# Left score products two pairs later, and one ScalarE copy ahead of e's high part at each chunk's start

### What does this kernel compute?

```python
sum_adj = adj @ x
attn_a = sigmoid(concat([sum_adj, x], 1) @ Wa.T + ba)
attn_b = sigmoid(concat([sum_adj, x], 1) @ Wb.T + bb)
h = x @ W_sa
s_left, s_right = h @ a_sa[0, :256], h @ a_sa[0, 256:]
scores = s_left[:, None] + s_right[None, :]
e = where(adj != 0, exp(-leaky_relu(scores, 0.01)), 0)
attn = e / (sum(e, axis=1, keepdims=True) + 1e-5)
x_a = attn @ h
x_b = adj @ (x @ W_gcnb) + b_gcnb
out = layernorm(x + sigmoid(attn_a * x_a + attn_b * x_b))
```

### Which lines change?

Three things are moved, nothing is added or left out. VectorE does the left products of groups 1, 2 and 3 at pairs 3, 5 and 7 instead of 1, 3 and 5, and the low part of the bias at pair 6 instead of 4. TensorE's spreads go from pairs 2, 4, 6 to 3, 5, 7, and ScalarE's `row_of_w` of groups 1, 2, 3 from pairs 5, 7, 8 to 6, 8, 9 (with `u_col`). At the first pair of chunks 1, 2 and 3 ScalarE copies the second pair's `a_t` before e's high part of the first pair, instead of at the start of the second.

```diff
                 sum_e_high(k)
                 sum_e_low(k)
-                if k in (2, 4, 6):
+                if k in (3, 5, 7):
                     spread_s_left(k // 2)
...
                 if k >= 2:
-                    copy_adj(k)
+                    if not (c and at == 1):
+                        copy_adj(k)
                     if k in (2, 4, 6):
                         exps(k // 2)
                     scale_adj(k)
+                if c and at == 0:
+                    copy_adj(k + 1)
                 if c and at == 1:
                     high_sums(c - 1, E0)
...
-                if k in (5, 7):
-                    row_of_w((k - 3) // 2)
+                if k in (6, 8):
+                    row_of_w(k // 2 - 2)
                 high_e(k)
...
-                if k == CPAIRS:
+                if k == CPAIRS + 1:
                     row_of_w(3)
...
-                if k in (1, 3, 5):
-                    dots(0, k // 2 + 1)
-                if k == 4:
+                if k in (3, 5, 7):
+                    dots(0, k // 2)
+                if k == 6:
                     low_bias()
```

### What does the profiler show before the change?

One profiled execution on the slowest core, in us unless ns is written; L12 is line 12 of the kernel. 1 busy time (PEld: TensorE's weight loads), 2 busy tenths in 40 slices (PEclk: granted clock), 3 DMA queues, 4 the chain that ended last, 5 costly groups with the idle time before them and its releaser, 6 DMA issues.

```text
span 218.0 us, 3496 instructions
## 1 busy us (share of the span) xinstructions
PE 202.5 (93%) x1166; PEld 165.0 (76%) x1166; DVE 160.2 (73%) x396; ACT 145.9 (67%) x262; POOL 52.2 (24%) x77
## 2 busy tenths in 40 slices
PE   6699799999999999999999899999999899999950
PEld 3577588787878888888787688887797788887850
DVE  2649999867696776777766787777766787958672
ACT  2397769687866858577953859578953849484453
POOL 3511111111002423231112323231122323222141
PEclk9999999999999999999999999999999999999995
DMA  5989999999816979495515969745008264555102
GB/s 167 295 301 372 344 278 295 311 311 296 234 51 204 281 145 283 95 270 124 184 36 214 270 145 255 157 97 99 0 29 277 44 119 88 107 114 96 48 0 96
DMA packets 19827, 38.89 MB, mean 178 GB/s; under 512 B 2017, under 2 KB 8033, under 8 KB 19810
## 3 DMA queue, kind: packets, MB, share of 16 engines
q0 software_dynamic: 4608, 16.78, 35.3%
q1 hardware_dynamic: 15202, 21.90, 29.5%
HBM read 19.80 MB, written 2.10 MB: 100 GB/s over the span
## 4 chain that ended last, share of the span: by engine, by line
PE 41%; DVE 26%; issue 15%; ACT 15%; POOL 1%; DMA 1%; POOLq 0%; DVEq 0%; ACTq 0%
PE acc L352 11%; PE acc L368 10%; DVE e_t L642 7%; ACT a_t L479 5%; PE acc L376 5%; PE post_bank L396 5%; ACT aq_t L487 4%; PE tp_bank L337 3%; DVE early L625 3%; DVE e_lo L650 3%; ACT e_hi L494 2%; DVE t_lo L667 2%; DVE gate_products L694 2%; DVE den_parts L656 2%; DVE x_parts L673 1%
## 5 line engine op out<-in xcount | busy, mean ns | idle before, releaser
L352 PE MATMUL acc<-a_t,x_parts 128*128 128x512 f32 x256 | 64.9, 395 | 3.1 <-ACT a_t L479 3.0
L368 PE MATMUL acc<-e_hi,x_parts 128*128 128x512 f32 x256 | 66.6, 402 | 0.0
L642 DVE SCALAR_TENSOR_TENSOR e_t<-w_row,p_col,aq_t 128x512 f32<-128x512 f32 x64 | 45.2, 747 | 22.0 <-ACT aq_t L487 20.3
L352 PEld LDWEIGHTS acc<-a_t,x_parts 128*128 128x128 f32 x256 | 46.8, 189 | 14.3 <-ACT a_t L479 2.0
L368 PEld LDWEIGHTS acc<-e_hi,x_parts 128*128 128x128 f32 x256 | 45.8, 188 | 8.4
L494 ACT ACTIVATE e_hi<-e_t 128x1024 fp32r<-128x1024 f32 x32 | 34.0, 1063 | 22.4 <-DVE e_t L642 21.8
L650 DVE TENSOR_TENSOR e_lo<-e_t,e_hi 128x1024 fp32r<-128x1024 f32 x32 | 39.1, 1221 | 9.2 <-ACT e_hi L494 9.0
L487 ACT ACTIVATE aq_t<-tp_bank,q_col 128x512 f32<-128x512 bf16 x64 | 40.8, 699 | 0.1
L479 ACT ACTIVATE a_t<-tp_bank 128x512 fp32r<-128x512 bf16 x64 | 34.6, 595 | 3.0 <-PE tp_bank L337 2.5
L376 PE MATMUL acc<-e_lo,x_parts 128*128 128x512 f32 x128 | 34.5, 391 | 0.0
L892 POOL DMA_DIRECT2D den_parts<-e_t x24 | 20.9, 870 | 36.4 <-DVE e_t L642 25.1
(11 more groups left out here) (92 smaller groups left out, 179.4 us busy)
## 6 DMA issues: line engine op xcount, KB each, us to landing
den_parts<-e_t POOLq DMA_DIRECT2D x32, 512.0 KB, 5.1
raw<-in_adj_dram SPq DMA_DIRECT2D x15, 1024.0 KB, 11.1
x_sb<-in_x_dram SPq DMA_DIRECT2D x4, 512.0 KB, 9.7
out_dram<-y_out SPq DMA_DIRECT2D x12, 128.0 KB, 1.7
raw<-in_adj_dram SPq DMA_DIRECT2D x2, 512.0 KB, 7.6
out_dram<-raw SPq DMA_DIRECT2D x4, 128.0 KB, 1.7
w_raw<-in_L_gnn_W_sa_dram SPq DMA_DIRECT2D x1, 256.0 KB, 2.8
w_raw<-in_L_gnn_W_gcnb_dram SPq DMA_DIRECT2D x1, 256.0 KB, 10.4
```

What stands on the lines that cost most here:

```text
L352: mm = nc.tensor.matmul(acc[A0 + h][:, :], x_parts[:, part, t, h * P:(h + 1) * P], a_t[:, u % A_SLOTS, :], start=(t == 0 and part == HI), ...
L368: nc.tensor.matmul(acc[E0 + h][:, :], x_parts[:, part, t, h * P:(h + 1) * P], e_hi[:, k % E_PAIRS, i, :], start=(t == 0 and part == HI), s ...
L642: nc.vector.scalar_tensor_tensor(out=e_t[:, k % E_PAIRS, i, :], in0=w_row[:, c, :], scalar=p_col[:, u % T:u % T + 1], in1=aq_t[:, u % AQ_S ...
```

### How long did it take before?

| | |
|---|---|
| time, median of 3 | 220.06 us (219.11 to 220.08) |
| profiled execution, its own time | 219.87 us |
| its span | 218.0 us |
| TensorE products busy | 202.5 us (93%) |
| VectorE busy | 160.2 us (73%) |
| ScalarE busy | 145.9 us (67%) |
| GpSimd busy | 52.2 us (24%) |

### What happened to the run time?

The kernel now needs 1.5% more time.

The changed kernel took 223.15 us (median of six runs, 223.05 to 223.24) against 220.07 us (219.11 to 220.27): ratio 1.015, 95% interval 1.0136 to 1.0165 (the two medians alone give 1.014). That is +3.1 us where 1.2 us less was forecast, and outside the range of 217.7 to 220.2 us; a time slower by over 0.5% had been given a chance of 0.07.

What follows compares the result with a forecast made beforehand. The prediction took TensorE to bound the middle of the kernel, so that only what lies on one of its waits counts. It summed 220.06 - 1.0 + 0.4 - 0.5 to 218.9 us, with a range of 217.7 to 220.2 us.

Steps and rivals of the forecast that it cites:

- TensorE's largest wait for a copy of the adjacency, 1.61 us at pair 3, shrinks when the products ahead of e go: -1.0 us: At pair 3: without four left products ahead, e, its high part, the copy and TensorE come 1.0 us earlier.
- The products spill over at pair 7: +0.4 us: At pair 7: products and clip take 1.55 us against VectorE's idle 1.13 us, delaying the first sums' low parts, +0.4 us.
- The copy of 1.07 us falls into ScalarE's idle 0.96 us before e's high part, at a cost of 0.1 us: Before e's high part of pair 8: early copy costs 0.1 us, next pair's scaling begins about 1 us earlier.
- About 0.2 us saved at each of three chunk starts, -0.5 us: At three chunk boundaries: TensorE's later waits of about 0.6 us shrink by only about 0.2 us each, -0.5 us.
- The strongest way to no gain, delays of 0.6 us and more at the chunk starts, ending at 220.3 us: At chunk boundaries: pair 7's spill and the early copy each delay the chain 0.6 us or more, eating the 1.0 us.
- The sum: Whole kernel: 220.06 - 1.0 + 0.4 - 0.5, put down as 218.9 us.

### Why was the prediction wrong?

**The main cause.** At the first pair of chunks 1 to 3 the early copy of the next pair's adjacency has no input yet: TensorE transposes that pair only after it has summed the first pair's adjacency. ScalarE works its queue in order, so it stood for 1.43 us at chunk 1, 2.39 us at chunk 2 (until 104.23 us) and 2.40 us at chunk 3, and e's high part, whose input was complete in the meantime, stood behind the copy. The loss from this is 5.0 us: with the left products moved but the copy at its old place the kernel took 218.11 us, with both 223.15 us. When the input is early there is no loss: with the transposes made early, and the copy still ahead of the high part, the kernel took 218.01 us, and the same reordering without the early copy 217.94 us. A bare wait for the transposes at that place, with no copy, took 221.01 us, about 2.9 us of the 5.0 (the runs of a kernel spread by up to 1.6 us here); the other 2.1 us came with the copy itself, which costs only on top of the wait. TensorE's transposes give a similar split: against the products alone the three chunk starts cost 3.05 us with the wait and 4.90 us with wait and copy. The Trainium skill, "PSUM — Partial Sum Buffer", section "Engine vs sequencer instructions", says that "ScalarE/VectorE/GpSimdE queues are strict FIFO"; the trace agrees, with a high part whose e was complete at 102.76 us (101.34 + 1.42) and which ran at 105.50 us.

**Step by step.**

- *TensorE's largest wait for a copy of the adjacency, 1.61 us at pair 3, shrinks when the products ahead of e go: -1.0 us.* The mechanism was right, the size too small. I let e start when both halves of its scaled adjacency were done (22.24 us); VectorE starts on the first half, at 21.69 instead of 23.25 us. TensorE's sums of that pair came 1.55 us earlier, and the products' half of the change alone took 1.9 us off (218.11 against 220.0 us). Some 0.5 us of that I had no term for: it came at the first chunk start, where TensorE took 7.57 us instead of 8.10 us from the transposes of pair 10 to those of pair 11. By the timelines the reason is the later `row_of_w`, which no longer stands ahead of the copy of pair 9; no run moved it alone.
- *The products spill over at pair 7: +0.4 us.* Right in kind and near in size. VectorE began e's low part at 50.07 us, 0.39 us after the high part had ended (48.62 + 1.06), since the left products of group 3 (48.51 to 50.07 us) stood ahead of it. ScalarE's copy of the first sums, which waits for all left products, stood for them too:

  ```profile
  50.03 1.09 ACT L523 ACTIVATE t_hi<-acc 128x512 fp32r<-128x512 f32 x2 [0.35 <-DVE s_col L628]
  ```

  From the transposes of pair 8 to those of pair 10, with one of TensorE's spreads (0.60 us) between them in either kernel, TensorE took 11.05 us (48.50 to 59.55 us) instead of 10.78 us (49.92 to 60.70 us): 0.27 us, where I had put 0.4 us.
- *The copy of 1.07 us falls into ScalarE's idle 0.96 us before e's high part, at a cost of 0.1 us.* This is the step that failed. Idle time on an engine is a place for an operation only if its input is there. In the trace of the kernel before, at chunk 1, the idle 0.96 us ended at 55.66 us, where the high part ran, and the transposes that the copy needs had only just begun:

  ```profile
  55.63 0.62 PE L337 MATMUL tp_bank<-ident_b,raw 128*128 128x128 bf16 x8
  ```

  The whole idle time lay before the input. The early copy could not run in it; it put its own wait ahead of ready work (1.43, 2.39 and 2.40 us at the three starts), and in place of 0.1 us the copy's move cost 5.0 us in all. I took the copy's length from the row and never asked when its input came. The scaling of the next pair, which I let begin 1 us earlier, began 0.69 us later at chunk 2 (106.45 against 105.76 us).
- *About 0.2 us saved at each of three chunk starts, -0.5 us.* Wrong in sign: against the kernel with only the products moved, the starts cost 1.14, 1.87 and 1.89 us by TensorE's transposes.
- *The strongest way to no gain, delays of 0.6 us and more at the chunk starts, ending at 220.3 us.* The right place and direction, but a third of the size at chunks 2 and 3, since it too counted no wait.
- *The sum.* 220.06 - 1.0 + 0.4 - 0.5 is 218.96 us, not the 218.9 us that I put down; it changes nothing here.

**Why so little of the delay was absorbed.** A chunk start is a chain through all four engines with little slack. In the timelines before and after, at chunk 2:

| | before, us | after, us | later by |
|---|---|---|---|
| transposes of pair 17 | 104.13 | 103.57 | -0.56 |
| e's high part, pair 16 (ScalarE) | 103.35 | 105.50 | 2.15 |
| e of pair 17 (VectorE) | 106.49 | 107.81 | 1.32 |
| low parts of e's sums (VectorE) | 107.82 | 109.14 | 1.32 |
| joining the denominators (VectorE) | 110.91 | 112.22 | 1.31 |
| `rstd` (GpSimd) | 114.06 | 115.38 | 1.32 |
| e of pair 18 (VectorE) | 114.78 | 116.10 | 1.32 |
| gates, then the copy of pair 19 (ScalarE) | 120.17 | 121.49 | 1.32 |
| transposes of pair 20 (TensorE) | 122.77 | 124.08 | 1.31 |

Measured against TensorE's lead of 0.56 us at the first row, the high part is 2.71 us late; 0.83 us of it goes into VectorE's slack before the next e, and 1.88 us arrives whole, about 19 us later, at TensorE. VectorE hands it on because its queue is in order as well: e's low part waits for the high part and holds the next e, the sums' low parts and the denominators. GpSimd's `rstd` stands behind its own wait for the denominators, and VectorE's next e behind that. The waits along this chain, in the timelines of GpSimd and of the other engines in the changed kernel:

```profile
114.74 0.62 POOL L901 DMA_DIRECT2D den_parts<-e_t  x1 [7.78 <-DVE den_sum L664]
115.38 0.58 POOL L887 TENSOR_TENSOR rstd<-var_eps,minus_half 128x1 f32<-128x1 f32 x1
```

```profile
115.99 0.16 DVE L767 SCALAR_TENSOR_TENSOR shift<-mean_var,rstd 128x1 f32<-128x1 f32 x1 [1.83 <-POOL rstd L887]
...
120.88 0.20 ACT L528 ACTIVATE attn<-z 128x2 f32<-128x2 f32 x1 [2.27 <-DVE z L723]
...
122.13 1.19 PE L352 MATMUL acc<-a_t,x_parts 128*128 128x512 f32 x4 [0.96 <-ACT a_t L479]
```

TensorE's last wait, for `a_t` of pair 19, was 0.60 us in the kernel before and is 0.96 us here. The other parts of the 1.88 us are the wait for `t_lo` (0.68 us), the wait for `den_sum` (0.45 us), and short issue gaps. That this chain carries the delay is read from the constant 1.32 us down the table and from these waits; no run cut one of its links alone.

### What carries over to other kernels?

Before an operation is moved into an engine's idle time, look up when its input is complete, not only how long it and the gap are: in an in-order queue an operation without input brings its wait along, and ready work stands behind it, as e's high part did here from 102.76 to 105.50 us. If the operation should still go earlier, its producer must go earlier first, as when the transposes went ahead of the sums (223.15 to 218.01 us). And judge the two halves of a combined change alone: here one was worth -1.9 us and the other +4.4 us, and together they measured +3.1 us, not +2.5 us.

### What was not expected of the hardware's schedule?

The costs did not add. With the products moved (218.11 us), the copy ahead of the high part with its input early cost 0.1 us (218.01 against 217.94 us), the wait without the copy about 2.9 us, and both together 5.0 us. The timelines of chunk 2 show why. Lateness is counted here against the kernel before and against TensorE's lead in each run (2.56, 1.09 and 0.56 us in the order of the rows):

| ahead of e's high part stands | high part of pair 16 late by, us | e of pair 17 late by, us | TensorE loses at this start, us |
|---|---|---|---|
| the copy, with its input early | 0.90 | 0.06 | 0.05 |
| the wait for the transposes, no copy | 1.76 | 1.24 | 1.24 |
| wait and copy | 2.71 | 1.88 | 1.87 |

Between the high part and VectorE's next e there are some 0.5 to 0.8 us of slack. It takes up nearly all of the copy when that comes alone, but it is there only once: the wait uses it up, and the copy behind the wait then adds to the loss. The granted clock was 0.98 to 0.99 in the profiled executions of all kernels, so it has no part in this.
